# Four gated cross-attention layers: looping layer 3's heads, and moving the early projections

## The diff under test

Layer 3's steps run in a loop of 32 steps, three times, behind 2 steps and ahead of the rest. So that the loop can address them, its keys are picked by a register, and its values of the current key/value head are copied by ScalarE into a buffer "vc" (128x2048), four times, as layer 2 does already with 128x1024. Early piece 0 of layer 3 moves from step NU-2 to NU-1 of layer 2, and piece 1, in layers 1 and 2, from behind the values of step NU to ahead of its transposes. Their copies by ScalarE move from the end of the attention's step NU to ahead of the copy of piece 2, in the feed-forward. The order of early pieces and transposes in the norms of layers 1 and 2 is changed, and the "A" chunk of the weight stream comes behind the early chunks. In the last head of layer 2 the sum of squares goes ahead of the output.

```diff
-       Attention("L2", HEADS, 2, 8), Attention("L3", HEADS, 4, 0)]
+       Attention("L2", HEADS, 2, 8), Attention("L3", HEADS, 4, 32)]
...
 NORM_ORDER = {
-    0: [("early", 2), ("early", 3)] + [("ln", j) for j in range(5)]
-    + [("R", 0), ("ln", 5), ("ln", 6), ("ln", 7), ("R", 1)]}
-for _n in (1, 2):
-    NORM_ORDER[_n] = [("early", 2), ("early", 3), ("ln", 0), ("ln", 1), ("early", 4), ("ln", 2), ("ln", 3),
-                      ("early", 5), ("ln", 4), ("ln", 5), ("A", 0), ("ln", 6), ("ln", 7), ("early", 6), ("A", 1),
-                      ("early", 7)]
+    n: [("early", 2), ("early", 3), ("ln", 0)]
+    + [w for j in range(1, 5) for w in ((("early", 3 + j),) if n and j < 4 else ()) + (("ln", j),)]
+    + [("A" if n else "R", 0), ("ln", 5)] + ([("early", 7)] if n else []) + [("ln", 6), ("ln", 7), ("A" if n else "R", 1)]
+    for n in range(3)}
...
-                order += [(f"F{n}", ("A",))] + early
+                order += early
         out += order
-        out += [(f"F{n}", c) for c in MLP_ORDER[n] if n not in (1, 2) or c != ("A",)]
+        out += [(f"F{n}", c) for c in MLP_ORDER[n]]
...
-                            keys = buf["kT"][:, h // 8, b, :]
+                            kv = at(L, lambda i: i // L.U // 8, k, it)
+                            keys = buf["kT"][:, kv, b, :] if it is None else \
+                                buf["kT"][:, bass.ds(kv, 1), b, :].rearrange("p a k -> p (a k)")
...
-                    elif n == 2:
-                        pe.wait_ge(s["vc"], at(L, lambda i: i // L.U // 4 + 1, k, it))
-                    elif k == 0:
-                        pe.wait_ge(s["j_out"], max(L.evac[("Vc", 0, B - 1)], L.evac[("Vx", 0, B - 1)]))
+                    else:
+                        per = 4 if n == 2 else 8
+                        pe.wait_ge(s["vc"], at(L, lambda i: i // L.U // per + 1, k, it))
...
-                                v = buf["v"][:, kt, b, tokens(h // 8)]
+                                v = buf["vc"][:, kt, b, :]
...
-                    if n == 1 and k == L.NU - 1:
-                        early(2, 0)
+                    if n < 3 and L.NU - 1 <= k <= L.NU:
+                        early(n + 1, k - (L.NU - 1))
                     if 1 <= k <= L.NU:
                         turn(k - 1, it)
                     if n == 2 and L.sums_head(k) and not L.parts(k):
-                        output(k - L.lag_o, it, range(2))
                         q_squares(L.sums_head, k, it)
-                        output(k - L.lag_o, it, range(2, B))
-                    if n == 2 and k == L.NU - 2:
-                        early(3, 0)
...
-                    if L.has_O(k) and not (n in (1, 2) and (L.parts(k) or n == 2 and L.sums_head(k))):
+                    if L.has_O(k) and not (n in (1, 2) and L.parts(k)):
                         output(k - L.lag_o, it)
                     if L.has_V(k):
                         values(k - L.lag_v, it)
-                    if n < 3 and k == L.NU:
-                        early(n + 1, 1)
...
             def early_out(n, no):
-                if n == 1 and no == 2:
+                if no == 2:
                     early_out(n, 0)
                     early_out(n, 1)
...
-                    per = 4 * L.U
-                    if n == 2 and k % per == 1 and k < L.NU:
+                    per = {2: 4 * L.U, 3: 8 * L.U}.get(n, 0)
+                    if per and k % per == 1 and k < L.NU:
                         if k > 1:
                             act.wait_ge(s["values"], at(L, lambda i: i - 1, k, it))
                         kv = at(L, lambda i: i // per, k, it)
                         cols = bass.ds(kv * P, P)
-                        copy(buf["vc"][:, :, :], buf["v"][:, :, cols]).then_inc(s["vc"], 1)
+                        if n == 2:
+                            copy(buf["vc"][:, :, :], buf["v"][:, :, cols]).then_inc(s["vc"], 1)
+                        else:
+                            copy(buf["vc"][:, :, :, :].rearrange("p a b d -> p (a b) d"),
+                                 buf["v"][:, :, :, :].rearrange("p a b d -> p (a b) d")[:, :, cols])\
+                                .then_inc(s["vc"], 1)
...
-                    if n < 3 and k == L.NU:
-                        early_out(n + 1, 0)
-                        early_out(n + 1, 1)
```

## The program it belongs to

```python
x = x + tanh(g_xattn[1]) * _L1_xattn_ref(_layernorm(x), ctx, mask, position_bias, ...)  # 32 heads x 128
x = x + tanh(g_ffn[1])   * _L1_ffn_ref(_layernorm(x), W_base, gate_W, A, B)             # mixture of 8 low-rank experts
x = x + tanh(g_xattn[2]) * _L2_xattn_ref(_layernorm(x), ctx, mask, ...)                 # 32 heads, 8 key/value heads
x = x + tanh(g_ffn[2])   * _L2_ffn_ref(_layernorm(x), gate_w, up_w, down_w, ...)        # SwiGLU
x = x + tanh(g_xattn[3]) * _L3_xattn_ref(_layernorm(x), ctx, Wq, Wk, Wv, Wo)            # 32 heads, 4 key/value heads,
x = x + tanh(g_ffn[3])   * _L3_ffn_ref(_layernorm(x), qweight, ...)                     # 256 keys (context and x)

def _L3_xattn_ref(latents, context, Wq, Wk, Wv, Wo):
    hidden = concatenate([context, latents], axis=1)
    q = (latents @ Wq).reshape(b, q_len, 4, 8, 128)
    k = (hidden @ Wk).reshape(b, kv_len, 4, 128);  v = (hidden @ Wv).reshape(b, kv_len, 4, 128)
    attn = softmax(einsum('bqhgd,bkhd->bhgqk', q, k) / sqrt(128))
    return einsum('bhgqk,bkhd->bqhgd', attn, v).reshape(b, q_len, 32 * 128) @ Wo
```

## Where the time went without the edit

| | |
|---|---|
| median of 3 runs | 2803.39 us (2801.25 to 2803.54) |
| the profiled execution | 2801.25 us, its span 2799.4 us |
| TensorE matmul busy | 2706.0 us, 97% |
| TensorE weight load busy | 2266.2 us, 81% |
| VectorE busy | 1737.1 us, 62% |
| ScalarE busy | 1108.9 us, 40% |
| GpSimd busy | 827.1 us, 30% |
| TensorE in the chain that ended last | 90% |
| TensorE busy, 1120 to 1190 us (layer 1 to its feed-forward) | 62.31 of 70 us |
| TensorE busy, 1750 to 1820 us (layer 2 to its feed-forward) | 63.97 of 70 us |
| TensorE busy, 2170 to 2240 us (layer 3's heads) | 70.00 of 70 us |

### Profiler output for the unedited kernel

The page is one execution under the profiler, slowest core; times in us unless marked ns, Lnnn a source line. Parts: engine busy times, 40 slices in busy tenths (PEclk is TensorE's granted clock), DMA queues, the critical chain, the costliest instruction groups (busy, mean ns, idle before and its releaser), DMA issues.

```text
span 2799.4 us, 44652 instructions
## 1 busy us (share of the span) xinstructions
PE 2706.0 (97%) x14480; PEld 2266.2 (81%) x14480; DVE 1737.1 (62%) x3407; ACT 1108.9 (40%) x3080; POOL 827.1 (30%) x707
## 2 busy tenths in 40 slices
PE   6997999999999999899999999999999999999998
PEld 5885788888888887677888888788878888888886
DVE  5756645546446446677999999844543555555557
ACT  3542333333333333135666666421123444444442
POOL 4002334334324324233222222255532222222200
PEclk8998999999999999999999999999999999999999
DMA  5001111111101101011110111012111001000000
GB/s 147 16 5 63 38 35 50 38 30 52 37 28 51 41 26 50 28 46 38 31 34 30 34 30 34 27 52 58 57 45 38 27 27 27 27 27 27 27 5 31
DMA packets 59786, 105.97 MB, mean 38 GB/s; under 512 B 7184, under 2 KB 11536, under 8 KB 59536
## 3 DMA queue, kind: packets, MB, share of 16 engines
q1 hardware_dynamic: 56448, 96.49, 12.2%
q10 hardware_dynamic: 3216, 7.81, 0.8%
HBM read 100.09 MB, written 2.10 MB: 37 GB/s over the span
## 4 chain that ended last, share of the span: by engine, by line
PE 90%; DVE 7%; ACT 2%; issue 1%; DMA 0%; POOL 0%; ACTq 0%; DVEq 0%; POOLq 0%
PE four L610 50%; PE outp L610 25%; PE value L610 9%; PE turned L957 4%; PE turned L732 1%; DVE stats L1616 1%; DVE x L1853 1%; PE turned L657 0%; PE value L657 0%; DVE nt L1744 0%; DVE probs L1758 0%; DVE xt_lo L1645 0%; DVE x L2059 0%; DVE probs L1640 0%; DVE nt L1580 0%
## 5 line engine op out<-in xcount | busy, mean ns | idle before, releaser
L581 POOL TENSOR_TENSOR w_hi<-raw,zero 128x512 fp32r<-128x512 f32 x347 | 371.6, 1071 | 1821.3 <-PE four L610 619.7
L1853 DVE SCALAR_TENSOR_TENSOR x<-outp,g_inv,x 128x512 f32<-128x512 f32 x768 | 548.6, 747 | 387.3 <-PE outp L610 386.6
L585 POOL TENSOR_TENSOR w_lo<-raw,w_hi 128x512 fp32r<-128x512 f32 x352 | 454.0, 1290 | 31.6 <-ACT w_hi L1238 4.4
L610 PE MATMUL four<-xt_hi,w_lo 128*128 128x512 f32 x1024 | 428.8, 419 | 5.4 <-DVE xt_lo L1645 4.7
L610 PE MATMUL four<-xt_hi,w_hi 128*128 128x512 f32 x1024 | 403.9, 394 | 0.0
L610 PE MATMUL four<-xt_lo,w_hi 128*128 128x512 f32 x1024 | 403.5, 394 | 0.0
L610 PE MATMUL outp<-w_hi,a_lo 128*128 128x512 f32 x800 | 326.2, 408 | 17.0 <-DVE a_lo L1949 7.8
L610 PE MATMUL outp<-w_hi,a_hi 128*128 128x512 f32 x800 | 317.7, 397 | 0.0
L610 PE MATMUL outp<-w_lo,a_hi 128*128 128x512 f32 x800 | 315.0, 394 | 0.0
L1443 ACT ACTIVATE probs<-probs,top 128x128 f32<-128x128 f32 x512 | 199.6, 391 | 210.0 <-DVE top L1897 125.8
L1238 ACT ACTIVATE pT<-turned 128x512 f32<-128x512 f32 x320 | 193.0, 603 | 223.6 <-PE turned L957 165.7
(11 more groups left out here) (275 smaller groups left out, 4529.8 us busy)
## 6 DMA issues: line engine op xcount, KB each, us to landing
raw<-in_stream SPq DMA_DIRECT2D x352, 256.0 KB, 2.6
ctx_raw<-in_ctx_t ACTq DMA_DIRECT2D x4, 512.0 KB, 6.2
x<-in_x_in ACTq DMA_DIRECT2D x2, 1024.0 KB, 11.0
kz<-kT SPq DMA_DIRECT2D x32, 64.0 KB, 2.7
pb<-in_position_bias ACTq DMA_DIRECT2D x1, 2048.0 KB, 8.1
out<-x SPq DMA_DIRECT2D x8, 256.0 KB, 2.0
qw<-in_qweight ACTq DMA_DIRECT2D x1, 768.0 KB, 4.1
ln_w<-in_ln_weight ACTq DMA_DIRECT2D x1, 256.0 KB, 2.7
```

The lines of the kernel that those rows point to most:

```text
L581: pool.tensor_tensor(w_hi[:, k, :], raw[:, k % RAW, :], zero[:, :].to_broadcast([P, D]), ALU.add)\
L585: pool.tensor_tensor(w_lo[:, k, :], raw[:, k % RAW, :], f32(w_hi[:, k, :]), ALU.subtract)\
L610: m = pe.matmul(out_, l, r, start=start, stop=stop, skip_group_check=True)
L1853: dve.scalar_tensor_tensor(out=x[:, b, :], in0=O[no_f(k) % 2][:, :], scalar=scale, in1=x[:, b, :], op0=ALU.mult, op1=ALU.add)\
```

## Timing with the edit

Run time went up by 0.98%.

The changed kernel takes 2828.56 us (median, 2826.79 to 2834.16) against 2803.17 us: 25.4 us slower, ratio 1.0098, 95% interval 1.0084 to 1.0112. By the ratio the loss is 27 us (24 to 31) and not 25.4: the medians carry an uncertainty of that kind. The forecast was 2815.5 us, in a range of 2807 to 2823.

The account below looks back on a forecast made before the run. The prediction took TensorE to bound nearly the whole kernel, so the change only fills or makes holes in it. Its terms, 2.2 + 3 + 3 + 4 = 12 us with the loop at 0, gave 2815.5 us, range 2807 to 2823.

Parts of the forecast that it names:

- layer 3 in a loop: Layer 3's loop itself: put at 0, since the loops of layers 1 and 2 show TensorE 99 to 100% busy.
- copies into vc: Layer 3: each copy takes about 2.1 us and holds back the values by 0.9 to 1.2 us, four times: +4 us.
- early pieces 0 and 1 and their copies moved: Tails of layers 1 and 2: outp starts later and late copies delay early pieces 2 and 3: +2.2 us and +3 us.
- new order in the norms: Norms of layers 1 and 2: waits appear before A 1 twice and behind the first A 1: +3 us.
- the two delays by the copies: Layer 1's tail: early pieces 2 and 3 need the late copies of pieces 0 and 1, so run 1.4 + 0.7 us later.
- the waits before A 1 and behind it: Norms: a wait of the 1.17 us kind before A 1 twice, and about 0.7 us behind the first A 1.
- The way to the other side: Norms and copies: even order closes waits after 0.84 us holes, copies hide behind queued matmuls: 2800 us; faster given 0.06.

## Looking back

### Why the forecast had the direction but missed half of the loss

The changed kernel lost 25.4 us where the forecast had 12. The table gives the four parts of the change, each as the difference of two measured kernels. Since they form a chain from one kernel to the other, they add up to the whole (but for 0.5 us between two times of measuring) by construction. What checks them is the last column, where one stretch of matmuls is timed in the traces of both kernels.

| part | forecast | medians | traces |
|---|---|---|---|
| layer 3 in a loop | 0 | 10.0 us | 9.2 us |
| copies into vc | 4 | 4.4 us | 6.3 us |
| early pieces 0 and 1 and their copies moved, with the sum of squares ahead of the output | 5.2 | 7.2 us | 8.0 us |
| new order in the norms, A behind the early chunks | 3 | 3.3 us | 5.4 us |
| sum | 12 | 24.9 us | |

In layer 3 the traces can be held against each other to 0.01 us: the kernels with unrolled heads and no copies all took 519.97 us there. Outside it kernels with the same code differ by about 1 us in one transition, so the last two rows are rougher, and just ahead of layer 3 the kernels with the moved pieces got 1.6 us back.

**The main cause: the loop, put at 0, costs 10.0 us.** With layer 3 unrolled again and all else of the change kept, the kernel took 2818.58 us instead of 2828.56. This is the step that failed: the forecast argued that the loops of layers 1 and 2 show TensorE 99 to 100% busy, so that a loop is free. That was true of those loops and did not carry over, because their bodies are shorter. Layer 3's loop has to have 32 steps, as its key/value head changes every 32. The body has 704 matmuls as the kernel writes them, layer 1's 480 and layer 2's 292; the trace shows more, as it has two records for a score or a value. In layer 3's loop TensorE stopped for 3.0 us at each of the two jumps back, with no semaphore to wait for, and the clock behind it dropped from its upper level (2.4 GHz) towards its lower (1.2 GHz): granted 0.74, and 22 matmuls in 5 us without a hole instead of 30. From one matmul to another across both jumps it took 533.11 us, and 523.86 unrolled, so a jump back costs 4.6 us.

That length is what matters is shown by the kernel before with layer 1's loop alone lengthened from 8 to 16 steps (960 matmuls, the same 48 steps in it): it went from 2803.66 to 2811.83 us, and had 5.5 us of such stops. While that loop runs, from 510 to 1055 us, the kernel before moves no packet of code on any queue, and the one with 16 steps moves 29 and 13: with 8 steps the passes reuse code that is on the engines, with 16 it is fetched again. Straight code comes without a stop (layer 3 of the kernel before kept TensorE at 520.00 of 520 us with 25 and 12 packets from 2180 to 2700 us; in the loop it took 30 and 25). At layer 3's first jump back one packet on one queue and two on the other came within the stop of 3.0 us. That TensorE waits for just these packets is inferred from the times: the profile does not say to which engine a packet goes, and no run changed the transfer alone.

The Trainium skill, "Runtime: NRT & Kernel Launch", section "Instruction fetch mechanics", states this rule: a taken branch whose target is not in the current window of 2 pages forces a transfer of the target page before execution can go on. This case's traces agree that such a stop exists, with 3.0 us for each such stop in layer 3 and 2.5 and 1.95 us (each beside a shorter one of 0.4 to 0.65 us) in the lengthened layer 1. They do not agree with the window of 2 pages, at 256 instructions a page: a pass of 8 steps of layer 1 has over 1000 matmuls and weight loads in the trace and ran with no stop and no transfer, and here the measurement decides. The same section gives TensorE's store as 128 KiB or 2048 instructions, which fits better. An estimate by that figure and the traces: a pass of layer 3's loop has 898 matmuls, 899 weight loads and 321 register, branch and semaphore instructions in the trace, 2118 and so just above it; a pass of 16 steps of layer 1 has 1087, 1087 and 267, above it; a pass of 8 steps has half of that, below it. Which length exactly is the limit was not measured: 480 matmuls in the body are free, 704 are not.

**The copies into vc, right in kind and near in size.** The forecast took twice layer 2's 1044 ns and a wait of about 1 us, four times: 4 us. The copies took 1.92 us, the values waited 0.62 us three times and 2.1 us the first time, and taking the copies away saved 4.4 us by the medians and 6.3 us in the traces.

**The moved early pieces, right in kind, too small in size.** These are the next layer's first two projections of the context, which filled TensorE at the end of an attention. The forecast said that piece 1, ahead of the last transposes, no longer hides the wait for the last a_lo and the statistics, and that the late copies of pieces 0 and 1 hold back piece 2. Both are seen: in layer 1 a wait of 1.17 us for a_lo, one unit earlier, went, but 1.61 us for a_lo and 1.19 us for x stand before the last unit's outp, and 1.47 us before piece 2. Up to the norm's first transpose the amount was right too: outp of the last unit but two began 0.9 us later in the changed kernel's trace than before, ahead of all that moved there, and the transpose 3.07 us later (1134.81 against 1131.74 us), so 2.15 us were added there, against 2.2 forecast. Its parts were not: the two delays by the copies that the forecast gave, 1.4 and 0.7 us, add up to 2.1 and not 2.2 us, and only one wait for a copy showed. Most of the missing 2 us are in layer 2, where the moved pieces cost 4.8 us in the traces against 3 forecast: behind its last values TensorE waits 1.61 us for a_lo, 1.19 us for x and 2.08 us for the late copies, and the stretch of 5 us in which piece 2 begins had a granted clock of 0.77. The sum of squares ahead of the output, of which the forecast said nothing, cost nothing: a wait of 1.54 us for it stands where there were two of 0.39 and 1.44 us, and the values behind it came 8.53 us later than before against 8.42 for the scores ahead of it.

**The norms, near in size partly by luck.** A 0 and A 1 are the two projections behind the norm's transposes. The forecast named the waits before A 1 and behind it in layer 1 (measured 1.72 and 0.69 us) and missed a third, 1.12 us before A 0. It also took every wait as lost, but the mixture behind layer 1 had 6.6 us of its own waits for VectorE and took 2.2 us of the delay into them. With the norm order alone the kernel before took 2806.97 us, +3.3, with an interval of 1 to 6 us; two misses that work against each other brought the forecast's 3 near it.

**The way to the other side did not happen.** The forecast's alternative was that the even spread of the norm order closes TensorE's holes and the copies hide behind queued matmuls: 2800 us. The hole of 0.84 us before the first transpose did close, but by work that came late, and the copies did not hide.

### What to carry to other kernels

A hardware loop with a short body (480 matmuls here) costs nothing that these traces show and moves no code while it runs; a longer one costs a stop at each jump back, here about 3 us of idle TensorE and 4.6 us with the slower clock behind it. So before a free loop is taken as proof for another, compare the lengths of the bodies and look whether the instruction queues' packets rise with each pass. Independent matmuls that cover a wait for VectorE at the end of a layer are worth their place: moving two such pieces one step earlier cost 7.2 us here.

### What the runs showed of the hardware

- A jump back over 704 matmuls of the program (32 steps) stopped TensorE for 3.0 us twice; over 960 (16 steps of layer 1) for 2.9 and 2.6 us in all; over 480 and 292 not at all. While the loop over 480 ran, no packet of code moved in 545 us.
- Behind the 3.0 us stop, to which 0.62 us of waiting 1.2 us earlier came, the granted clock was 0.92 and 0.74 in the next two stretches of 5 us; around the stops of the lengthened layer 1 it stayed at 1.00. So the same kind of stop cost 4.6 us each in layer 3 and 3.3 us each in the lengthened layer 1, timed from one matmul to another across both.
- A hole costs more than its idle time: at the copies in the unrolled layer 3 TensorE idled 2.1 us once and about 0.7 us three times, 4.2 us in all, and the same matmuls took 6.3 us longer than without the copies.
